# Recurrent mixer with an int8 product: transposing DMA for the quantised rows, two PSUM banks for R, reordered queues

### Which function is being tuned?

```python
def absmax_scale(x, axes):
    return jnp.maximum(jnp.max(jnp.abs(x), axis=axes, keepdims=True), 1e-12) / 127.0

def attn(x, time_decay, mix_v, mix_r, Wv, Wr, Wo):      # x: 8 x 2048 x 512
    d = jnp.exp(-jnp.exp(time_decay))
    # scan over the 2048 tokens: prev[t] = state before t, state = x[t] + state * d
    v_in = x * mix_v + prev * (1.0 - mix_v)
    r_in = x * mix_r + prev * (1.0 - mix_r)
    v = jnp.einsum('bsh,oh->bso', v_in, Wv)
    r = jax.nn.sigmoid(jnp.einsum('bsh,oh->bso', r_in, Wr))
    return r * jnp.einsum('bsh,oh->bso', v, Wo)

def ffn(lhs, rhs):
    lhs_scale, rhs_scale = absmax_scale(lhs, (2,)), absmax_scale(rhs, (0,))
    q_lhs = jnp.clip(jnp.round(lhs / lhs_scale), -127, 127).astype(jnp.int8)
    q_rhs = jnp.clip(jnp.round(rhs / rhs_scale), -127, 127).astype(jnp.int8)
    return (q_lhs @ q_rhs).astype(jnp.float32) * lhs_scale * rhs_scale

xn = layernorm(x)
out = x + attn(xn, ...) * silu(ffn(xn, rhs))
```

### What was edited?

- The quantised row `y` becomes int16 in SBUF (ScalarE, no bias), a DMA that transposes writes it to `yT`, and ScalarE copies `yT` from SBUF to bfloat16 `qT`, one slot later than before relative to the row. TensorE's four transposes per tile, the identity for them and the bias constants go.
- R alternates between two PSUM banks (the second was the bank of those transposes).
- The state of a whole sequence lies in one buffer, so ScalarE's 128x1 `carry` copy per slot goes.
- ScalarE's order in a slot becomes: mix, sigmoid of f1, integers, receptance, upper halves, normalise, scale rows. The sigmoid of tile u waits for the output of tile u-2 and no longer for that of u-1.
- GpSimd's order becomes: sf*f1, *p2, r_lo, v_lo, addition to x, rstd. TensorE's becomes: R, VO, F, turning of xn. VectorE's small scale steps move behind `gate_v`.
- The queue of DMAs (SyncE) is written out for all slots.

```diff
@@ buffers @@
-        y = sb("y", [P, 2, H])
+        y = sb("y", [P, 2, H], I16)
+        yT = sb("yT", [P, 2, HC, P], I16)
-        state = sb("state", [P, 2 * HC, GTOK + 1])
+        state = sb("state", [P, HC, S + 1])
+        R_pair = [R_ps, Y_ps]
@@ SyncE, slot @@
+                if live(u, 4):
+                    wait(sp, y_done, u + 5)
+                    wait(sp, q_done, u + 3)
+                    sp.dma_start_transpose(yT[:, r % 2, :, :], y[:, r % 2, :]).then_inc(yT_done[r % 2], 16)
                 if live(u, 0):
                     wait(sp, out_done, u + 1)
                     sp.dma_start(out_rows[bass.ds(u * P, P), :], x_sb[:, r % RING, :])
@@ TensorE, slot @@
-                    wait(pe, sr_done, u + 1)
-                    fp32_product(R_ps, r_hi, r_lo, wr_hi, wr_lo, ...)
+                    wait(pe, sr_done, u)
+                    fp32_product(R_pair[(r + 1) % 2], r_hi, r_lo, wr_hi, wr_lo, ...)
...
+                if live(u, 1) and not closing(u):
+                    int8_product(u, r)
                 if live(u, 6):
...
-                if live(u, 4):
-                    wait(pe, y_done, u + 5)
-                    wait(pe, q_done, u + 4)
-                    for c in range(HC):
-                        last = pe.transpose(YT_ps[:, c * P:(c + 1) * P], ...)
-                    last.then_inc(yT_done, 1)
-                if live(u, 1) and not closing(u):
-                    int8_product(u, r)
@@ ScalarE @@
             def integers(u, r):
-                wait(act, yT_done, u + 4)
-                act.activation(qT[:, (r + 3) % (2 * GT), :], YT_ps.bitcast(I16), ACT.Identity,
-                               bias=neg_base[:, 0:1]).then_inc(q_done, 1)
+                wait(act, yT_done[r % 2], pairs(u, r, 2) * 16 + 16)
+                wait(act, F_done, u - 1)
+                act.copy(qT[:, (r + 2) % GT, :], yT[:, r % 2, :, :].rearrange("p c t -> p (c t)")).then_inc(q_done, 1)
             def scale_rows(u, r):
-                act.activation(y[:, r % 2, :], xn[...], ACT.Identity, bias=magic[:, 0:1], scale=linv[:, g, j:j + 1])
+                wait(act, yT_done[r % 2], pairs(u, r, 2) * 16 + 16)
+                act.activation(y[:, r % 2, :], xn[...], ACT.Copy, scale=linv[:, g, j:j + 1])
-            def carry(u, r):
...
@@ ScalarE, slot @@
-                if live(u, 6):
-                    carry(u, r)
-                if live(u, 3):
-                    integers(u, r)
-                late = (r + 9) % GT == 0 and not first
-                if live(u, 9) and not late:
-                    normalise(u, r)
-                if live(u, 4):
-                    scale_rows(u, r)
+                if live(u, 5):
+                    mix_x(u, r)
                 if live(u, 0):
                     wait(act, f1_done, u + 1)
-                    wait(act, out_done, u)
+                    wait(act, out_done, u - 1)
                     act.activation(sf[:, r % 2, :], f1[:, r % 2, :], ACT.Sigmoid).then_inc(sf_done, 1)
+                if live(u, 2):
+                    integers(u, r)
+                if live(u, 1) and not first:
+                    receptance(u, r)
                 if live(u, 5):
                     upper_halves(u, r)
-                if live(u, 9) and late:
+                if live(u, 9):
                     normalise(u, r)
-                if live(u, 1) and not first:
-                    receptance(u, r)
-                if live(u, 6):
-                    mix_x(u + 1, r + 1)
+                if live(u, 4):
+                    scale_rows(u, r)
@@ GpSimd, slot @@
                     pool.tensor_tensor(sf, sf, f1, ALU.mult).then_inc(silu_done, 1)
+                    # *p2 (prod_done) here, ahead of r_lo and v_lo
                 ... r_lo, v_lo ...
-                    # *p2 (prod_done) was here
                     pool.tensor_tensor(x_sb, x_sb, sf, ALU.add).then_inc(out_done, 1)
```

More of the change, by code:

```diff
@@ L37 @@
 MAGIC = 12582912.0
-LOW_BASE = 16384.0
 INT8_MAX = 127.0
@@ L88, in mixer_kernel @@
         r_lo = sb("r_lo", [P, 2, HC, GTOK], F16)
-        qT = sb("qT", [P, 2 * GT, HC * P], BF16)
+        qT = sb("qT", [P, GT, HC * P], BF16)
         gate = sb("gate", [P, 8, H])
@@ L101, in mixer_kernel @@
         ident = sb("ident", [P, P])
-        neg_base = sb("neg_base", [P, 1])
-        ident16 = sb("ident16", [P, P], BF16)
-        magic = sb("magic", [P, 1])
         neg_half = sb("neg_half", [P, GT])
@@ L141, in mixer_kernel @@
         R_ps, VO_ps, F_ps, Y_ps = psum("R_ps"), psum("VO_ps"), psum("F_ps"), psum("Y_ps")
-        YT_ps = Y_ps[:, :].bitcast(BF16)[:, 0:H]
         XT_ps = [psum("XT0"), psum("XT1")]
@@ L169, in mixer_kernel @@
         xn_done, amax_done, lscale_done, linv_done = sem("xn_done"), sem("amax_done"), sem("lscale_done"), sem("linv_done")
-        y_done, yT_done, q_done = sem("y_done"), sem("yT_done"), sem("q_done")
-        xT_done, tmix_done, carry_done, scan_done = sem("xT_done"), sem("tmix_done"), sem("carry_done"), sem("scan_done")
+        y_done, q_done = sem("y_done"), sem("q_done")
+        yT_done = [sem("yT_even"), sem("yT_odd")]
+        xT_done, tmix_done, scan_done = sem("xT_done"), sem("tmix_done"), sem("scan_done")
         state_zero = sem("state_zero")
@@ L214, in groups, with pairs @@
             return (u + ahead) // GT if isinstance(u, int) else (u - r) // GT + (r + ahead) // GT
+        def pairs(u, r, ahead):
+            return (u + ahead) // 2 if isinstance(u, int) else (u - r) // 2 + (r + ahead) // 2
         def wait(eng, semaphore, value):
@@ L244, in slot @@
                     sp.dma_start(out_rows[bass.ds(u * P, P), :], x_sb[:, r % RING, :]).then_inc(out_stored[r % RING], 16)
-            slot(-LEAD - 2, -LEAD - 2)
-            slot(-LEAD - 1, -LEAD - 1)
-            each_slot(sp, slot, prepare)
+            for u in (-LEAD - 2, -LEAD - 1):
+                slot(u, u % SEQ)
+            for u in range(-LEAD, NT):
+                prepare(u)
+                slot(u, u % SEQ)
             for ring in range(RING):
@@ L254, in _ @@
         def _(pe):
-            pe.wait_ge(ident_ready, 2)
+            pe.wait_ge(ident_ready, 1)
             def turn(source, blocks, banks, turned):
@@ L316, in int8_product @@
                 for c in range(HC):
-                    last = pe.matmul(F_ps[:, :], qT[:, (r + 1) % (2 * GT), c * P:(c + 1) * P], wq[:, c, :],
+                    last = pe.matmul(F_ps[:, :], qT[:, (r + 1) % GT, c * P:(c + 1) * P], wq[:, c, :],
                                      start=(c == 0), stop=(c == HC - 1))
@@ L327, in slot @@
                         pe.wait_ge(wr_ready, HC)
-                    wait(pe, sr_done, u + 1)
-                    fp32_product(R_ps, r_hi, r_lo, wr_hi, wr_lo, g, j, r_hi_done, r_lo_done, group_end).then_inc(R_done, 1)
+                    wait(pe, sr_done, u)
+                    fp32_product(R_pair[(r + 1) % 2], r_hi, r_lo, wr_hi, wr_lo, g, j, r_hi_done, r_lo_done, group_end).then_inc(R_done, 1)
                     if isinstance(u, int) and u == -1:
@@ L345, in slot @@
                     turn_weights(u)
-                if live(u, 4):
-                    wait(pe, y_done, u + 5)
-                    wait(pe, q_done, u + 4)
-                    for c in range(HC):
-                        last = pe.transpose(YT_ps[:, c * P:(c + 1) * P],
-                                            y[:, r % 2, :].bitcast(BF16)[:, 2 * c * P:2 * (c + 1) * P:2], ident16[:, :])
-                    last.then_inc(yT_done, 1)
-                if live(u, 1) and not closing(u):
-                    int8_product(u, r)
             each_slot(pe, slot)
@@ L387, in mix_x @@
                 c, p = (r + 5) % GT, (r + 5) % 2
+                if isinstance(u, int) and u == 0:
+                    act.wait_ge(wvo_ready, HC)
+                    act.wait_ge(wq_ready, 1)
                 wait(act, xT_done, u + 6)
@@ L418, in scale_rows @@
                 wait(act, linv_done, groups(u, r, 4) + 1)
-                act.activation(y[:, r % 2, :], xn[:, (g % 2) * GT + j, :], ACT.Identity, bias=magic[:, 0:1],
-                               scale=linv[:, g, j:j + 1]).then_inc(y_done, 1)
-            def carry(u, r):
[L423 to L426, removed]
+                wait(act, yT_done[r % 2], pairs(u, r, 2) * 16 + 16)
+                act.activation(y[:, r % 2, :], xn[:, (g % 2) * GT + j, :], ACT.Copy, scale=linv[:, g, j:j + 1]).then_inc(y_done, 1)
             def receptance(u, r):
                 wait(act, R_done, u + 2)
-                act.activation(sr[:, (r + 1) % 2, :], R_ps[:, :], ACT.Sigmoid, scale=wback[:, 1:2]).then_inc(sr_done, 1)
+                act.activation(sr[:, (r + 1) % 2, :], R_pair[(r + 1) % 2][:, :], ACT.Sigmoid, scale=wback[:, 1:2]).then_inc(sr_done, 1)
             def slot(u, r):
@@ L450, in slot @@
                         upper_halves(u, r)
-                    if u == -2:
-                        carry(u, r)
                     return
@@ L456, in slot @@
                     halve_wvo(u)
```

(68 more changed lines are left out.)

### What did one profiled run look like?

How to read it: one execution, slowest core, us unless ns; L and a number is a source line. 1 busy time by engine, 2 the same in 40 slices (tenths; PEclk the granted TensorE clock), 3 DMA queues, 4 the chain that set the end, 5 groups by cost and what they waited for, 6 DMA issues and landing times.

```text
span 968.7 us, 15595 instructions
## 1 busy us (share of the span) xinstructions
PE 902.4 (93%) x4620; PEld 443.7 (46%) x4684; DVE 712.2 (74%) x1140; ACT 715.6 (74%) x1295; POOL 821.7 (85%) x782
## 2 busy tenths in 40 slices
PE   2789999999999999999999999999999999999997
PEld 2444444444444444444444444444444444444443
DVE  5998777777777777777777777777777777777642
ACT  4587778777778777777877777777777787777752
POOL 1268988989988899898898998889889888898886
PEclk9799999999999999999999999999999999999999
DMA  9002222222222122222222222222222222221111
GB/s 320 27 1 67 86 68 76 77 65 76 76 76 76 65 77 75 76 76 66 77 74 76 74 67 79 73 76 76 65 76 76 76 75 65 76 76 38 40 42 57
DMA packets 40580, 71.57 MB, mean 74 GB/s; under 512 B 5744, under 2 KB 5744, under 8 KB 40560
## 3 DMA queue, kind: packets, MB, share of 16 engines
q1 hardware_dynamic: 40560, 71.33, 23.1%
HBM read 37.75 MB, written 33.55 MB: 74 GB/s over the span
## 4 chain that ended last, share of the span: by engine, by line
POOL 64%; issue 24%; PE 2%; ACT 2%; POOLq 1%; DVE 0%; ACTq 0%
POOL gate L724 16%; POOL gate L734 16%; POOL v_lo L730 15%; POOL x_sb L736 12%; POOL rstd L743 3%; ACT gate L475 2%; POOL r_lo L728 1%; POOLq L219 1%; POOL mrs L745 1%; POOL vpe L741 1%; POOL nmr L747 1%; PE R_ps L306 0%; PE VO_ps L308 0%; PE VO_ps L307 0%; PE VO_ps L306 0%
## 5 line engine op out<-in xcount | busy, mean ns | idle before, releaser
L650 DVE SCALAR_TENSOR_TENSOR gate<-VO_ps,wback,gate 128x512 f32<-128x512 f32 x128 | 96.1, 751 | 224.7 <-ACT gate L430 213.8
L475 ACT ACTIVATE gate<-gate 128x512 f32<-128x512 f32 x128 | 80.7, 630 | 213.1 <-POOL x_sb L736 209.6
L724 POOL TENSOR_TENSOR gate<-gate 128x512 f32<-128x512 f32 x128 | 162.8, 1272 | 81.3 <-ACT gate L475 81.3
L306 PE MATMUL R_ps<-wr_hi,r_hi 128*128 128x512 f16 x512 | 195.3, 381 | 30.9 <-ACT gate L430 28.6
L306 PE MATMUL VO_ps<-wvo_hi,v_hi 128*128 128x512 f16 x512 | 194.1, 379 | 0.2 <-DVE gate L650 0.2
L307 PE MATMUL R_ps<-wr_lo,r_hi 128*128 128x512 f16 x512 | 194.0, 379 | 0.0
L308 PE MATMUL R_ps<-wr_hi,r_lo 128*128 128x512 f16 x512 | 194.0, 379 | 0.0
L307 PE MATMUL VO_ps<-wvo_lo,v_hi 128*128 128x512 f16 x512 | 194.0, 379 | 0.0
L308 PE MATMUL VO_ps<-wvo_hi,v_lo 128*128 128x512 f16 x512 | 194.0, 379 | 0.0
L736 POOL TENSOR_TENSOR x_sb<-x_sb,gate 128x512 f32<-128x512 f32 x127 | 161.4, 1271 | 10.0
L734 POOL TENSOR_TENSOR gate<-gate 128x512 f32<-128x512 f32 x127 | 161.6, 1273 | 0.6
(11 more groups left out here) (123 smaller groups left out, 1312.6 us busy)
## 6 DMA issues: line engine op xcount, KB each, us to landing
x_sb<-in_L_attn_x_dram SPq DMA_DIRECT2D x128, 256.0 KB, 2.7
out_dram<-x_sb SPq DMA_DIRECT2D x128, 256.0 KB, 2.0
gate<-in_L_attn_Wr_dram SPq DMA_DIRECT2D x1, 1024.0 KB, 6.4
gate<-in_L_attn_Wo_dram SPq DMA_DIRECT2D x1, 1024.0 KB, 7.8
wv_in<-in_L_attn_Wv_dram SPq DMA_DIRECT2D x1, 1024.0 KB, 10.4
rhs_in<-in_L_ffn_rhs_dram SPq DMA_DIRECT2D x1, 1024.0 KB, 12.5
mix<-n_L_attn_time_mix_v_dram SPq DMA_DIRECT2D x1, 2.0 KB, 3.6
mix<-n_L_attn_time_mix_r_dram SPq DMA_DIRECT2D x1, 2.0 KB, 4.0
```

Of the source, the lines that this page charges most:

```text
L306: pe.matmul(bank[:, :], hi[:, g, c, cols], w_hi[:, c, :], start=(c == 0), stop=False)
L724: pool.tensor_tensor(sf[:, r % 2, :], sf[:, r % 2, :], f1[:, r % 2, :], ALU.mult).then_inc(silu_done, 1)
```

### How long did it take before?

| | kernel before |
|---|---|
| time, median of 3 | 971.35 us |
| the profiled execution: time, span | 970.62 us, 968.7 us |
| TensorE (PE) busy | 902.4 us (93%), 4620 instructions |
| GpSimd (POOL) busy | 821.7 us (85%), 782 |
| ScalarE (ACT) busy | 715.6 us (74%), 1295 |
| VectorE (DVE) busy | 712.2 us (74%), 1140 |
| granted TensorE clock | 0.988 of full speed |
| DMA: store of a tile, issue to landing | 2.0 us, 256 KB |
| DMA: load of a tile, issue to landing | 2.7 us, 256 KB |
| chain that ended last | POOL 64%, issue 24%, PE 2%, ACT 2% |

### What happened to the run time?

New time over old: 0.9289, so faster.

The changed kernel takes 902.38 us (median of 4, 901.68 to 904.12) against 971.38 us before; the ratio is 0.9289, 95% interval 0.9271 to 0.9306. The profiled execution took 901.68 us, with a span of 899.9 us and a granted clock of 0.989.

A forecast was written before the change was run, and what follows sets the result against it. With the ring of waits opened, GpSimd (26.1 us per four slots) and TensorE (26.0) were to bound at 26.4 together. Gains of 60 us in about 28 groups and 3 us after them: 971.35 - 63 = 908 us, range 894 to 932.

The forecast's parts named there:

- a ring of waits: Sigmoid waits for GpSimd's previous addition, GpSimd for that sigmoid; said to bound the old kernel at 28.54 us per four slots.
- GpSimd keeps its work: GpSimd over four slots: 28.54 us less three idle times of 0.80 us, giving 26.1 us.
- TensorE needs 6.49 us a slot: TensorE without the transposes of y: 5.19 + 0.44 + 4 x 0.216 = 6.49 us a slot, 26.0 for four.
- The two will not fit perfectly: GpSimd and TensorE at nearly equal pace: 26.4 us per four slots, gaining 2.1, over about 28 groups 60 us.
- The eight slots after the last rstd steps: Slots following the 28 groups: claimed to gain some 0.3 us each, 3 us together.
- the fill's 1.7 us and the drain's -1.3 us: Start and end of the kernel: the prediction said they change by little, and gave no size.
- The second R bank takes away TensorE's wait for the receptance: TensorE's R matmuls: a second bank was claimed to remove this wait; no separate time was given.
- The transposing DMA has over 8 us before its tile is read: Turning y by DMA: a slot and a half of slack, landing like a store in 2.0 us, never waited for.
- The named risk: Transposing DMA at 8 us or more a tile stalls ScalarE every slot: some 1,080 us; chance of slower 0.10.

### Why was the prediction right, and which of its steps were not?

The prediction was 908 us, 894 to 932; measured were 902.38 us. The main cause of the gain is a ring of waits that the change opens: ScalarE's sigmoid of a tile had waited for GpSimd's addition of the tile before, and GpSimd's next step for that sigmoid. Relaxing this one wait in the kernel before gave 920.03 us, 51 of the 69 us; putting it back into the changed kernel gave 977.33 us, all of the gain gone. With the ring open TensorE bounds at 6.70 us a slot, until the transposing DMA takes 0.22 us of transposes from it: with R in one bank the changed kernel took 921.18 us where TensorE turns the rows and 902.59 us where the DMA does. Then GpSimd's own list bounds: with three quarters of its addition to x left out the changed kernel took 894.34 us.

- *GpSimd keeps its work and needs 26.1 us for four slots, once its three holes of 0.80 us are closed.* Right in kind, and measured were 26.27 us. The sum left out the new order of GpSimd's steps: a slot lasts 6.11 us, where the kernel with the old order, the relaxed wait, the DMA and the later read of the turned row shows 6.04 us and 25.97 us for four, so the old list without its holes is a little shorter than 26.1 and the new order adds 0.30.
- *TensorE needs 6.49 us a slot.* Measured were 6.48 us, slot after slot where three quarters of GpSimd's addition were left out.
- *The two will not fit perfectly, 26.4 us for four slots, a gain of 2.1 us in each of 28 groups, 60 us together.* Measured: 2.22 us, 62.2 us together. The loss by misfit, 0.3 us, isn't there in the steady groups, since GpSimd waits for no engine. That 26.4 still lies so near 26.27 is in part luck: the cost of GpSimd's new order, which the prediction did not name, is of about that size.
- *The eight slots after the last rstd steps gain 0.3 us each.* Here the step failed: they gain 0.77 us each (6.88 to 6.11 us), 6.2 us together and not 3 (eight times 0.3 are 2.4, which the sum rounded up). Without the rstd steps GpSimd's slot of 6.11 us is shorter than TensorE's 6.48, and it had fallen behind and could work off what lay finished: the output step that began at 843.16 us did so 2.8 us after its sigmoid had ended, the one at 867.61 us 1.0 us after. That is 3 us of the 6 by which the sum was short; 2 more are the larger gain of the groups, and the fill's 1.7 us and the drain's -1.3 us nearly cancel.
- *The second R bank takes away TensorE's wait for the receptance.* The step failed, without cost to the sum: with R in one bank the changed kernel took 902.59 us. The wait was the ring's shadow: the sigmoid that waits for GpSimd's addition stands ahead of the receptance in ScalarE's list. With only the wait for the addition relaxed, and one bank, no wait of TensorE for the receptance is left between 200 and 800 us, and it ran at 6.70 us a slot.
- *The transposing DMA has over 8 us before its tile is read and lands like a store, 2.0 us.* The slack was right, 8.5 us. The landing takes 2.8 us and not 2.0; the stores that the prediction took to be of the same size are 256 KB, a turned tile is 128 KB. The issue comes 1.4 us late, since SyncE's queue first waits for a store to land. What the prediction did not name is that this slack is made by reading the turned row one slot later. With the relaxed wait and the DMA but the old, earlier read, the kernel took 959.25 us, and ScalarE waited for the transfer for 145.4 us between 200 and 800 us; with the later read alone added it took 895.08 us (three of four executions; the fourth took 1539.92 us at a mean granted clock of 0.559 and stays unexplained).

The named risk, a slow DMA that stalls ScalarE, did not come true in the changed kernel. Its mechanism is real, and does not need 8 us a transfer: 5.9 us from row to landing were enough where the row was read in the next slot.

The reordered queues, with the second bank and the contiguous state, are not where the gain lies: the kernel that keeps all of them old and has only the relaxed wait, the DMA and the later read took 895.08 us, 7 us less than the full change. Four slots differ by 0.30 us, times 28 about 8 us, which is GpSimd's 0.07 us a slot. Between 200 and 800 us GpSimd stood 13.2 us in all before the step that needs the result just made in the new order, and 7.3 us in the old one. In the new order the multiplication by p2 directly follows the product it needs, and starts 1.42 us after it; in the old order the dependent neighbours are p2's product and the addition, 1.35 us apart. The same shows with the ring closed: with the wait for the addition put back, the changed kernel's last slots take 6.94 us against 6.88 in the kernel before. That GpSimd's order is what costs it is read from these rows; its order was not put back alone, and the contiguous state and the other engines' orders were not tried one by one.

### What carries over to other kernels?

When several engines wait in turn, look for the ring first: here one buffer's worth of relaxed wait was worth 51 us, and all other parts nothing while it was closed. Then write down the list of every engine without its holes, by start times; the longest is the new bound, and the next one says how much more can be had (here 0.35 us in 26.27). A DMA put in place of an engine's step needs its reader moved back as well: count from the row's end over the queue's own waits and the landing, not from the transfer's time alone.

### What did the runs show of the hardware?

- A transposing DMA of a 128x512 int16 tile (128 KB) lands 2.8 us after its issue, where the plain store of 256 KB takes 2.0 us, and it holds SyncE's queue 1.19 us against 0.34. The Trainium skill, Advanced Engine Details and Errata, X-Bar Transpose (TRN2), calls transposing DMAs on TRN2 as fast as regular ones; these rows, for single tiles issued one by one, do not bear that out: half the bytes took 0.8 us more.
- VectorE's 128x4 tensor_scalar for lscale took 182 ns on average before and 952 ns in the changed kernel, where it stands behind the multiplication of VO:

```profile
536.03 1.12 DVE L611 TENSOR_SCALAR lscale<-amax 128x4 f32<-128x4 f32 x1
```

GpSimd's multiplication began at 535.85 and lasts 1.28 us, and VectorE's instruction ended with it, at 537.15. In the kernel before, the same instruction took 0.17 us in the middle of a GpSimd step of the row statistics that lasts 1.02 us:

```profile
116.80 1.02 POOL L743 TENSOR_TENSOR rstd<-vpe,neg_half 128x4 f32<-128x4 f32 x1
...
117.43 0.17 DVE L626 TENSOR_SCALAR lscale<-amax 128x4 f32<-128x4 f32 x1
```

The Trainium skill, SBUF — State Buffer, Who interferes with whom, says that a tensor_scalar in a 2-port mode and a GpSimd instruction exclude each other for the whole of the one that came first. The rows of the 128x512 multiplication agree with that; the mode itself isn't shown by them. The rows of the kernel before differ from it, as far as the profile places them: GpSimd's 128x4 step came first and ran until 117.82 us, and VectorE's instruction ended at 117.60 beside it. No cost of the longer instruction shows in the time here: VectorE has 2% of the chain that ended last.
